# Moving small jobs between ScalarE, VectorE and TensorE in a conditioned residual kernel

### What does this kernel compute?

```python
# x: (64, 32, 512); weight: (512, 512); lora_A: (64, 512); lora_B: (512, 64)
lora_delta = lora_B @ lora_A * 0.5
cb = codebook / max(abs(codebook))              # 64 levels
scale = exp(scale_log)                          # one per row and group of 128
normalized = (weight + lora_delta).reshape(512, 4, 128) / scale
idx = searchsorted((cb[:-1] + cb[1:]) / 2, normalized, side='left')
w = (cb[idx] - normalized) + normalized
w_eff = (w * scale).reshape(512, 512) + lora_delta
x = x + x @ w_eff.T
x = x + einsum('bct,bcd->bdt', x, weights[token])   # one 32 x 32 matrix per batch row
```

### Which lines change?

The clearing of the LoRA padding moves from VectorE to ScalarE, and TensorE's warm-up has six matmuls in place of five. Of ScalarE's four placements of late row groups, the last two now stand behind the evictions of z pairs 1 and 2. The turn of weight tile 0 stands between the two row groups of the last z pair. For pairs 6 and 7 TensorE subtracts nothing; VectorE computes `z_lo` as PSUM less `z_hi`, inside the chains of weight tile 1. `raise_links(2)` goes ahead of the first output copy.

```diff
-WARM_UP = 5
+WARM_UP = 6
-TURN0_AFTER = 6
+DVE_LOW = (6, 7)
...
# ScalarE
+            nc.scalar.activation(lora_sb[R:].rearrange("p (o n) -> p o n", n=P),
+                                 ident[R:].rearrange("p (o n) -> p o n", o=1).broadcast_to([P - R, (T + O) // P, P]),
+                                 ACT.Copy, scale=0.0).then_inc(lora_padded, 1)
             clear_blocks(0).then_inc(blocks_clear, 1)
             clear_blocks(HALF_RT).then_inc(late_blocks_clear, 1)
...
-            for q in range(PB):
+            def place_late(q):
                 nc.scalar.activation(own_block(q, HALF_RT), turned_block(q, HALF_RT), ACT.Copy
                                      ).then_inc(late_blocks_ready, 1)
+
+            place_late(0)
+            place_late(1)
...
             for p in range(PAIRS):
                 round_z(p)
-                if p >= 1:
+                if p >= 1 and p - 1 not in DVE_LOW:
                     low_z(p - 1)
-                if p == TURN0_AFTER:
+                if p in (1, 2):
+                    place_late(p + 1)
+                if p == PAIRS - 2:
                     high_m(0)
             raise_links(1)
+            raise_links(2)
             copy_out(0)
-            raise_links(2)
-            low_z(PAIRS - 1)
             raise_links(3)
...
# TensorE
-            def make_z(p):
+            def make_z(p, between=None):
...
                 for r in (2 * p, 2 * p + 1):
+                    if r == 2 * p + 1 and between:
+                        between()
...
+                if u == 0 and b == NB - 1:
+                    for p in DVE_LOW:
+                        pe.wait_ge(z_lo_ready[p], 1)
...
-            for p in range(PAIRS):
+            for p in range(PAIRS - 1):
                 make_z(p)
-                if p >= 1:
+                if p >= 1 and p - 1 not in DVE_LOW:
                     less_high(p - 1)
-                if p == TURN0_AFTER:
-                    turn(0)
-            product(0)
-            less_high(PAIRS - 1)
-            for n in range(1, N_OUT - 1):
+            make_z(PAIRS - 1, between=lambda: turn(0))
+            for n in range(N_OUT - 1):
                 product(n)
...
# VectorE
-            V.memset(lora_sb[R:], 0.0).then_inc(lora_padded, 1)
...
+            def low_z(p):
+                dve.wait_ge(z_hi_ready[p], 1)
+                V.tensor_tensor(pair(z_lo, p), z_rows_in_psum(p), pair(z_hi, p).bitcast(F32), ALU.subtract
+                                ).then_inc(z_lo_ready[p], 1)
...
                 cut_links(u, 1)
+                if u == 1:
+                    low_z(DVE_LOW[0])
                 add_identity(u)
                 cut_links(u, 2)
+                if u == 1:
+                    low_z(DVE_LOW[1])
                 make_eff(u, add_chains(u, cut_links(u, 3)))
```

### What did one profiled run look like?

How to read it: one execution, slowest core, us unless ns; L and a number is a source line. 1 busy time by engine, 2 the same in 40 slices (tenths; PEclk the granted TensorE clock), 3 DMA queues, 4 the chain that set the end, 5 groups by cost and what they waited for, 6 DMA issues and landing times.

```text
span 78.5 us, 1129 instructions
## 1 busy us (share of the span) xinstructions
PE 73.3 (93%) x384; PEld 60.5 (77%) x384; DVE 55.0 (70%) x157; ACT 48.2 (61%) x70; POOL 1.9 (2%) x9
## 2 busy tenths in 40 slices
PE   4899999599999999999999999999999999999960
PEld 4644469499999998888887888887888878888950
DVE  4897999999999926496999989999989511000000
ACT  1964779978888898999218695328882333320320
POOL 4500000000000000000000000000000000000000
PEclk9999999999999999999999999999999999999999
DMA  1599999990000000030330303330232032133041
GB/s 20 194 319 374 404 401 387 382 373 22 0 8 0 0 0 0 0 134 0 134 138 8 134 0 141 126 134 22 112 131 104 31 134 104 38 134 134 27 173 67
DMA packets 5526, 9.90 MB, mean 126 GB/s; under 512 B 656, under 2 KB 944, under 8 KB 5520
## 3 DMA queue, kind: packets, MB, share of 16 engines
q1 hardware_dynamic: 5328, 9.77, 33.9%
q10 hardware_dynamic: 192, 0.06, 0.3%
HBM read 5.63 MB, written 4.19 MB: 125 GB/s over the span
## 4 chain that ended last, share of the span: by engine, by line
PE 86%; ACT 6%; DVE 3%; issue 2%
PE ps L452 56%; PE ps L429 14%; PE ps L411 6%; PE ps L436 5%; ACT blocks L341 3%; PE ps L491 3%; PE ps L447 2%; ACT z_hi L346 1%; ACT delta L329 1%; DVE halves L529 1%; DVE halves L527 1%; ACT x_sb L399 0%; DVE chosen L533 0%; DVE lora_sb L530 0%; DVE chosen L528 0%
## 5 line engine op out<-in xcount | busy, mean ns | idle before, releaser
L452 PE MATMUL ps<-z_hi,m_lo 128*128 128x512 f32 (+1 forms) x68 | 17.6, 381 | 0.0
L452 PE MATMUL ps<-z_lo,m_hi 128*128 128x512 f32 (+1 forms) x68 | 17.4, 378 | 0.0
L452 PE MATMUL ps<-z_hi,m_hi 128*128 128x512 f32 (+1 forms) x68 | 17.4, 377 | 0.0
L369 ACT ACTIVATE x_sb<-ps 128x512 f32<-128x512 f32 x15 | 8.9, 593 | 13.4 <-PE ps L452 13.4
L429 PEld LDWEIGHTS ps<-blocks,x_sb 128*128 128x128 f32 x128 | 15.3, 192 | 0.9 <-issue 0.5
L429 PE MATMUL ps<-blocks,x_sb 128*128 128x128 f32 x128 | 15.4, 275 | 0.0
L662 DVE SCALAR_TENSOR_TENSOR kept<-norm,top,raised 128x512 f32<-128x512 f32 x18 | 12.7, 748 | 3.2 <-ACT raised L359 3.1
L452 PEld LDWEIGHTS ps<-z_lo,m_hi 128*128 128x128 f32 x68 | 12.2, 188 | 2.8 <-ACT m_hi L364 0.6
L452 PEld LDWEIGHTS ps<-z_hi,m_hi 128*128 128x128 f32 x68 | 12.4, 188 | 2.4
L452 PEld LDWEIGHTS ps<-z_hi,m_lo 128*128 128x128 f32 x68 | 12.1, 188 | 2.2
L359 ACT ACTIVATE raised<-kept,top_step 128x512 f32<-128x512 f32 x18 | 12.1, 716 | 1.1 <-DVE kept L662 1.0
(11 more groups left out here) (79 smaller groups left out, 57.4 us busy)
## 6 DMA issues: line engine op xcount, KB each, us to landing
x_sb<-in_x SPq DMA_DIRECT2D x8, 512.0 KB, 7.6
out<-x_sb SPq DMA_DIRECT2D x15, 256.0 KB, 2.4
w_sb<-in_weight SPq DMA_DIRECT2D x4, 256.0 KB, 7.2
lora_sb<-in_lora SPq DMA_DIRECT2D x1, 256.0 KB, 3.6
out<-x_sb SPq DMA_DIRECT2D x2, 128.0 KB, 1.9
halves<-in_experts SPq DMA_DIRECT2D x1, 64.0 KB, 2.0
levels_sb<-in_levels ACTq DMA_DIRECT2D x1, 40.0 KB, 1.9
tok_sb<-in_tokens ACTq DMA_DIRECT2D x1, 16.0 KB, 2.2
```

The source lines that it names most:

```text
L369: nc.scalar.activation(out_sb[:, n], out_bank(n), ACT.Copy).then_inc(out_copied, 1)
L452: made = nc.tensor.matmul(dst, mm[:, u, g * P:(g + 1) * P], zz[:, g, n_cols], start=first and g == 0, stop=last and g == G - 1)
```

### What were the times without the change?

| | before |
|---|---|
| median time | 80.66 us |
| profiled execution | 80.32 us |
| its span | 78.5 us |
| TensorE (PE) busy | 73.3 us, 93% |
| VectorE (DVE) busy | 55.0 us, 70% |
| ScalarE (ACT) busy | 48.2 us, 61% |
| `z_lo` copy on ScalarE, 128x1024 | mean 1018 ns |
| `m_lo` subtraction from PSUM on VectorE, 128x512 | mean 688 ns |
| the two matmuls of one `less_high`, in the chain | 0.46 to 0.47 us |

### What was expected?

TensorE, 93% busy, was taken as the bound; of 1.4 us saved before the first product some 0.8 remain, less a 0.1 us wait, plus 0.3 us from the start: about 1.1 us, giving 79.3 us, range 78.4 to 80.3.

### Did it help?

The edit saved 2.7% of the run time.

The changed kernel takes 78.41 us (four runs, 78.21 to 78.63) against 80.66 us. The ratio is 0.9732, 95% interval 0.9672 to 0.9793: faster by 2.25 us, where 1.36 us were forecast. The profiled execution took 78.21 us, its span 76.4 us, so the span shrank by 2.1 us.

A forecast was written before the change was run, and what follows sets the result against it.

The forecast's parts named there:

- the start gives 0.3 us: At the kernel's start: with the padding clear off VectorE, the pick matmul begins about 0.3 us earlier.
- the condition: At the start: only if the early matmuls also run faster is the gain larger, up to 1.5 us in all.
- the warm-up holds the pick until about 3.8 us: At the start: the added warm-up passes, about 0.23 us apart, should hold TensorE until about 3.8 us.
- the z stage saves 1.4 us up to the first product: Z stage: 0.90 us rounding wait removed, 0.9 us of subtractions removed, about 0.35 us lost at pair 4.
- The wait for ScalarE's rounding: Z stage: TensorE's 0.90 us wait behind four late row groups goes once two are moved later.
- the last late placement: Z stage: the fourth placement ends just behind z pair 3 and should cost pair 4 about 0.35 us.
- VectorE's chain for weight tile 1: Second turn: two remainders of 1.25 us each bring the last eff only 0.25 us earlier; TensorE waits about 0.8 us.
- The start of that chain: VectorE's first chain on tile 1 can begin about 1.8 us earlier, since ScalarE is free sooner.
- the 0.8 us that were to survive: After TensorE's wait at the second turn, some 0.8 us of the 1.4 us saved remain.
- a wait of 0.1 us for m_lo follows: Behind the second turn: TensorE waits 0.1 us for m_lo.
- The danger named: VectorE's chain gains nothing from starting earlier; remainders push the second turn 2 us back, near 82.5 us; slower by over 2%: 0.05.

### Why was the prediction right in direction and too low in size?

The main cause of the 2.25 us is TensorE's speed at the start. In the kernel before the passes of the pick (the matmul that selects the matrices by token) and of the LoRA matmuls behind it ran at half speed, 0.86 us apart, until about 8.6 us; in the changed kernel they stand 0.43 us apart from 5.2 us on. In the two profiles that shortened the two groups by 2.06 us, and the z stage began 2.16 us sooner. The runs bear it out: one more warm-up matmul in the kernel before, and nothing else, took 79.14 us in place of 80.56 us in the same job (ratio 0.9831, interval 0.9762 to 0.9899); with the padding moved to ScalarE too it took 78.61 us (0.9781, 0.9704 to 0.9858). With the new order alone and the old start it took 80.12 us (0.9975, 0.9921 to 1.0028).

- Step: the start gives 0.3 us, and more only if the early matmuls also run faster. This is the term that was mis-sized. In the chain the earlier pick itself gave 0.12 us, and the condition, priced at 0.4 us at most (1.5 us in all in place of 1.1), gave 2.06 us. The rows needed were in the trace of the kernel before: a pick pass of 512 columns took about 1.0 us where the last LoRA passes stood 0.43 us apart, and TensorE had a hole of 0.55 us between warm-up and pick. They were not read as a slow clock with a time at which it ends; the granted clock read 1.00 throughout.
- Step: the warm-up holds the pick until about 3.8 us. Right by the timeline (3.78 us), 3.99 us in the chain.
- Step: the z stage saves 1.4 us up to the first product. It saved 0.59 us (19.15 us from the first z matmul before, 18.56 after). One of the two subtractions taken away had stood behind the first product, so only 0.47 us of the 0.9 counted here. The wait for ScalarE's rounding, 0.90 us, did go, and with it about 0.25 us by which the matmuls behind it had run longer. But the last late placement cost 1.0 us and not 0.35: the subtraction of pair 2 was done near 17.35 us and pair 4 began at 18.14, 0.79 us later, and then took 2.02 us in place of 1.78. With all placements in front again this stretch took 18.91 us, so placing two late was worth 0.35 us in the traces, where the forecast's terms gave 0.55.
- Step: VectorE's chain for weight tile 1, with two remainders (`z_lo`) of 1.25 us each, makes TensorE wait about 0.8 us at the second turn (that of tile 1). Right in kind: each took 1.22 us, and the turn ended about 1.0 us later than TensorE's own work would have let it (11.41 us from the first product to its end, 10.42 with one remainder on VectorE, where TensorE does not wait). The start of that chain was misjudged: it came 1.06 us sooner apart from the gain of the start, not 1.8, as the z stage that feeds it had saved less. So of the 0.8 us that were to survive up to the end of this turn, 0.1 us did in these profiles, and 0.28 us in the profile of the kernel with the new order alone.
- Step: a wait of 0.1 us for m_lo follows. Right: the stretch to the third turn took 11.09 us in place of 10.96.
- The danger named, that the remainders push the second turn 2 us back, did not come, since ScalarE was free sooner, as argued. But two remainders were one too many by the profiles: with only one on VectorE the way from the first z matmul to the end of the second turn took 29.26 us in place of 29.97, and with none 29.75. In the runs, on top of placements done by GpSimd, going from two to one gave 0.98 us in one job (78.93 to 77.95 us).

The sum of the profiles is 2.16 us from the start and 0.1 us from the order, less 0.13 us behind the second turn, as the spans have it (78.5 and 76.4 us). The time, 78.41 us, lay inside the stated range (78.4 to 80.3) by 0.01 us, and that is luck: a term that was too small by 1.9 us and one that was too large by 0.4 to 0.7 us partly cancelled. A gain of over 2% had been given the smaller chance, 0.42 against 0.53 for less. What stays open is how the early gain divides between closing the hole and the added warm-up: starting the five warm-ups later, so that they run into the pick, gave 79.21 us, ratio 0.9905 (0.9864 to 0.9946), against 0.9831 (0.9762 to 0.9899) for the sixth.

### What carries over to other kernels?

Read the spacing of equal matmuls over the first microseconds before pricing anything there: here a factor of two in it was worth 2.06 us, more than any wait nearby (the longest 0.90 us), and closing a hole of 0.55 us between warm-up and first real work paid. When work moves to an engine that has idle time, move it piece by piece and look at which engine ends last at the next hand-over: here, by the profiles, the first remainder paid 0.49 us and the second gave 0.71 us back. An engine that is idle is not free to use when its copies slow a neighbour, as GpSimd's did VectorE.

### What did the runs show of the hardware that was not expected?

- The moment at which TensorE turns fast differs between executions of the same start. The kernel with only the order changed has the very start of the kernel before, yet its z stage began at 10.31 us, against 10.97. With the start of the changed kernel (8.81 us) three others began it at 9.02, 9.35 and 9.85 us, so the 2.16 us between the two main profiles is the largest such difference here. Runs of the kernel before, over several jobs, spread over 79.4 to 81.0 us. The Trainium skill, "TensorE: Matmul & The Clock Gate", Part 1, says that the slow level is the default, that activity releases it, and that the moment varies from run to run; these traces agree, with slow passes at the start of each and the spread just given. It also calls the loss less than 1% of a typical kernel's span; here the part that was saved, 2.06 us of 78.5, is 2.6%.
- With the late placements moved to GpSimd, its copies of 32x256, 0.68 us each, stretched VectorE operations on a few columns from 0.17 to about 0.6 us. The Trainium skill, "SBUF — State Buffer", section "SBUF: two separate sides", says that GpSimd and a VectorE operation with two inputs from SBUF exclude each other for a whole instruction. The stretched ones (0.59 to 0.63 us) all have two such inputs, so the trace agrees, though no VectorE operation with one input ran beside these copies to compare. In the kernel with GpSimd placements and one remainder one did: a VectorE copy of 32x256 took 0.68 us where the one before it took 0.36, so two inputs are not the only case.
- How fast TensorE restarts behind a wait differs within one kernel. In the changed kernel ScalarE's last placement ended at 17.72 us and the matmul that it released began at 18.14, 0.42 us later, its weights having been loaded only then; in four other runs with the placements in the same order that took 0.25 us. Behind ScalarE's rounding in the kernel before it took 0.05 us (15.38 to 15.43), though there too the weights were loaded only then. No run shows what makes the difference.
